# LN2 of the linear half normalised by GpSimd instead of VectorE

## The chip, the cores and the metric

The kernel runs on one core of a Trainium2 chip. The metric is the device time of one execution in microseconds (us). Three runs of the kernel before took 2517.84, 2518.53 and 2527.41 us; the median is 2518.53 us.

## The reference, cut to what matters

The input x has 8 batches of 1024 tokens with 256 features. Four residual blocks follow each other: linear attention, a gated recurrent block (called ffn), softmax attention, and the same ffn once more. Ahead of each block stands a layer norm without weights.

```python
def _layernorm(x, axis=-1, eps=1e-05):
    m = jnp.mean(x, axis=axis, keepdims=True)
    v = jnp.var(x, axis=axis, keepdims=True)
    return (x - m) / jnp.sqrt(v + eps)

x = x + linear_attention(_layernorm(x), Wq, Wk, Wv, Wo)
x = x + ffn(_layernorm(x), wf, uf, ..., in_c)
x = x + softmax_attention(_layernorm(x), Wq, bq, ..., bo)
x = x + ffn(_layernorm(x), wf, uf, ..., in_c)
```

The ffn runs over the 8 batches as its time steps (the linear half carries a state of 1024 x 256 from one batch to the next) and needs its layer norm's output for the gates and for a product with wo. LN1 is the norm ahead of an attention, LN2 the one ahead of an ffn.

## The kernel before, in words

The work is cut into two phases: phase 1 is the linear half (linear attention and its ffn), phase 2 the softmax half. Each is a pipeline over the batches. A stage has 144 steps, numbered k, and in a stage b three batches are in work: the norm of batch b + 2 (LN1) and the projections of batch b + 1, the attention of batch b itself, and for batch b - 1 the output product, LN2, and the gates of the ffn. Every engine's program is a loop over the same steps, written by hand; each engine runs its list in order, and semaphores tie the engines to one another. So the order around LN2 is fixed by the step numbers in each engine's `fill` and, for GpSimd, by the order of calls at lines 1795 to 1812.

In the linear half the attention of a batch goes in 8 chunks of 128 tokens, 18 steps each. TensorE makes the own scores of a chunk (`own_scores`, L615), VectorE masks them in four pieces (`own_mask`, L1404) and takes the running sum (`sum_in`, L1414), TensorE makes the chunk's product (`chunk_out`, L657 and L667), ScalarE copies it, TensorE turns it (`chunk_turned`, L675), and VectorE divides by the denominator (`take_chunk`, L1422 to L1424). The next chunk's own scores wait for that.

Beside it lies the work of batch b - 1. VectorE adds the attention's output to the residual tile XR (L1579), makes LN2's statistics (L1583) in steps 26 to 33, and from them mean, variance and, by Newton steps, the reciprocal root (`newton`, L1286 to L1301) in steps 34 to 40. In steps 45, 47, 48 and 50 it normalises XR into XN, two tiles of 128x256 at a time (`normalise`, L1444). GpSimd takes each pair of tiles as it comes and subtracts the part that bf16 holds, which leaves the low part XL (`ln_low`, L1792). At step 54 TensorE waits for all four pairs of low parts and turns the tiles, high parts first (`turn_part`, L549); ScalarE and VectorE copy the turned tiles out (L1088, L1397), and the product with wo (L569) and the gates (L583) follow.

VectorE's other work there is `phi` for the batch b + 1 (L1434, L1435), at steps 13, 22, 37 and 42. GpSimd's list in a stage is: low part of the attention's output (`chunks_low`), the split of the first half of the queries into even and odd heads (`split_q`, L1742), LN2's part, the second `split_q`, LN1 of batch b + 2 (which GpSimd normalises itself, L1771, except for the first two batches), `chunks_low` and the low part of the state (`state_low`, L1707).

SP's queue loads the next batch's residual into XR once LN2 has read the tile (`load_residual` waits for the semaphore ln_norm1), and stores the product with wo behind it.

Which engine normalises is told by `by_vector`; `layer_norm` on GpSimd reads it too. Where `by_vector` is false, GpSimd first waits for a semaphore that says that the statistics are there:

```python
if not by_vector(phase, which, b):
    pool.wait_ge(sem[f"stat{which}_{phase}"], b + 1)
...
for c in range(4):
    if not by_vector(phase, which, b):
        normalise(phase, which - 1, src, c)
        if c:
            ln_low(phase, done, c - 1)
...
ln_low(phase, done, 3)
```

Of the kernel before, what the change touches and what calls it, by code (L numbers as in the profile page):

```python
# [13 lines left out]
B, T, D = 8, 1024, 256  # L14
# [102 lines left out]
def by_vector(phase, which, b):  # L117

    if phase == 1:
        return which == 2 or b < 2  # L120
    return (which, b) in ((1, 0), (2, B - 1))


# [4 lines left out]
def turned_before(phase, which, b):  # L128
    n = NORMS.index((phase, which, b))
    return KT * (TURNS.index(NORMS[n - 1]) + 1) if n else 0  # L130


def mixer_kernel(nc, x, weights, cols, rows, key_rows, masks, out):
    with ExitStack() as ctx:
# [6 lines left out]
        sem = {}  # L141
# [125 lines left out]
        def pair(t, c):  # L267
            return t[:, 2 * c:2 * c + 2, :].rearrange("p n d -> p (n d)")
# [8 lines left out]
        def batch_in(b):  # L277
            return 0 <= b < B
# [967 lines left out]
        def _(dve):  # L1246
            w = Counts()
            def step(instruction):
                instruction.then_inc(sem["dve_step"], 1)
                dve.wait_ge(sem["dve_step"], w.next("dve_step"))  # L1250
# [30 lines left out]
            def newton(which, n):  # L1281

                rs = RS[:, which, :]
                if n == 0:
                    for t in range(NT):
                        i = dve.bn_aggr(MV[:, which, t, :], ST[:, t, :])  # L1286
                    step(i)
                elif n == 1:
                    step(dve.tensor_scalar(VE[:, :], MV[:, which, :, 1], LN_EPS, None, ALU.add))
                elif n == 2:  # L1290
                    step(dve.tensor_scalar(rs.bitcast(I32), VE[:, :].bitcast(I32), 1, None, ALU.logical_shift_right))
                elif n == 3:
                    step(dve.tensor_scalar(rs.bitcast(I32), rs.bitcast(I32), -1.0, float(0x5F3759DF),
                                           ALU.mult, ALU.add))
                elif n % 3 == 1:
                    step(dve.tensor_tensor(NY[:, :], rs, rs, ALU.mult))
                elif n % 3 == 2:
                    step(dve.scalar_tensor_tensor(out=NY[:, :], in0=NY[:, :], scalar=-0.5, in1=VE[:, :],
                                                  op0=ALU.mult, op1=ALU.mult))
                else:  # L1300
                    i = dve.scalar_tensor_tensor(out=rs, in0=NY[:, :], scalar=1.5, in1=rs, op0=ALU.add, op1=ALU.mult)  # L1301
                    step(i)
# [89 lines left out]
            def general_in():  # L1392
                dve.wait_ge(sem["g_dve"], w.next("g_dve"))
                return general_of["dve"].pop(0)[:, :]

            def turned_in(dst, part):
                dve.tensor_copy(dst[part][:, 1, :], general_in().bitcast(BF16)).then_inc(sem["xt_dve"], 1)  # L1397
# [30 lines left out]
            def phi(nb, r):  # L1428
                n = 4 * nb + r
                dve.wait_ge(sem["sp_log"], n + 1)  # L1430
                if r % 2 and nb >= 2:
                    dve.wait_ge(sem["pv_done"], NT * (nb - 1))
                t = QK[:, r % 2, :]
                step(dve.tensor_scalar(t, t, 0.0, PHI_EPS, ALU.max, ALU.add))  # L1434
                dve.tensor_tensor(KF[nb % 2][:, r // 2, :] if r % 2 else t, t, U, ALU.add).then_inc(sem["phi_done"], 1)  # L1435
                if nb == 0 and r % 2 == 0:
                    dve.wait_ge(sem["phi_done"], n + 1)
                    for odd in range(2):
                        i = dve.tensor_scalar(QH[0][odd][r // 2], t, even_odd[:, odd:odd + 1], None, ALU.mult)
                    i.then_inc(sem["q_split"], 1)  # L1440
# [7 lines left out]
            def plain_values_in(nb, c):  # L1448
                if c == 0 and nb >= 2:
                    dve.wait_ge(sem["pv_done"], NT * (nb - 1))  # L1450
                dve.tensor_copy(V[nb % 2][:, 2 * c:2 * c + 2, :].rearrange("p n (h v) -> p n h v", v=HV)[:, :, :, 0:HD],
                                general_in().rearrange("p (n h v) -> p n h v", n=2, v=HD)
                                ).then_inc(sem["v_ready1"], 1)
# [107 lines left out]
            def fill(b, k):  # L1561
                nb, pb, fb = b + 1, b - 1, b + 2
                if batch_in(nb):
                    if k in (3, 5):
                        turned_in(XT1, (k - 3) // 2)
                    places = (27, 29, 39, 41) if nb else (14, 16, 39, 41)
                    if k in places:
                        plain_values_in(nb, places.index(k))
                    if k in (13, 22, 37, 42):
                        phi(nb, (13, 22, 37, 42).index(k))  # L1570
                if batch_in(pb):
                    if k in (15, 17):
                        turned_in(XT2, (k - 15) // 2)
                    if k in (19, 21, 23, 25):
                        c = (k - 19) // 2
                        bank = general_in()
                        if c == 0:
                            dve.wait_ge(sem["x2_in1"], 16 * (pb + 1))
                        dve.tensor_tensor(pair(XR, c), bank, pair(XR, c), ALU.add).then_inc(sem["x3_done1"], 1)  # L1579
                    if 26 <= k < 34:  # L1580
                        if k == 26:
                            dve.wait_ge(sem["x3_done1"], 4 * (pb + 1))
                        i = dve.bn_stats(ST[:, k - 26, :], XR[:, k - 26, :])  # L1583
                        if k == 33:
                            step(i)
                    if 34 <= k < 41:
                        for n in range(2 * (k - 34), min(2 * (k - 34) + 2, NEWTON)):
                            newton(1, n)
                    if k in (45, 47, 48, 50):
                        if k == 45:  # L1590
                            dve.wait_ge(sem["xt_dve"], turned_before(1, "ln2", pb))
                        normalise(1, XR, (45, 47, 48, 50).index(k))
                    if k in (56, 58):
                        turned_in(XT2, (k - 56) // 2)
                    if k in (88, 106, 124, 142):
                        gates(1, (k - 88) // 18)
                if batch_in(fb):
                    at = k + 48 if fb == 1 else k
                    if 62 <= at < 70:
                        if at == 62:  # L1600
                            dve.wait_ge(sem["xa_full1"], 16 * (fb + 1))
                        i = dve.bn_stats(ST[:, at - 62, :], XA[:, at - 62, :])
                        if at == 69:
                            step(i)
                    if at == 70 and fb == 0:
                        set_constants()
                    if 70 <= at < 77:
                        for n in range(2 * (at - 70), min(2 * (at - 70) + 2, NEWTON)):
                            newton(0, n)
                        if at == 76:  # L1610
                            dve.sem_inc(sem["stat1_1"], 1)
                    if by_vector(1, 1, fb) and at == 77:
                        if turned_before(1, "ln1", fb):
                            dve.wait_ge(sem["xt_dve"], turned_before(1, "ln1", fb))
                        for c in range(4):
                            normalise(0, XA, c)
                if b == -2 and k == 80:
                    split_weights(0, 0, [QK[:, r, :] for r in range(2)], 0)
                if b == -2 and k == 81:
                    set_rows()  # L1620
                if b == 0:
                    if k == 46:
                        set_mask_rows()
                    if k in (81, 86, 99, 104):
                        split_weights(8, 4, WS, 2, ((81, 86, 99, 104).index(k),))
                    if k in (117, 135):
                        set_state(k == 117, k == 135)

            for s in STAGES:
                b, k = s // BATCH, s % BATCH  # L1630
# [34 lines left out]
            for s in STAGES:  # L1665
                b, k = s // BATCH, s % BATCH
# [246 lines left out]
```

## Time and profile before

| what | value |
|---|---|
| median of 3 runs | 2518.53 us |
| the profiled execution | 2519.05 us, span 2517.2 us |
| TensorE busy (matmul) | 2119.3 us, 84% of the span |
| VectorE busy | 1696.5 us, 67% |
| ScalarE busy | 1264.0 us, 50% |
| GpSimd busy | 773.3 us, 31% |
| mean granted TensorE clock | 0.938 |

Start times below count from the start of the span. Phase 1 fills about the first 1060 us. In the rows PE is TensorE, DVE VectorE, ACT ScalarE and POOL GpSimd; an L with a number is the line of the kernel. A timeline row tells the start, the duration, engine, line, operation and tiles, and in brackets how long the engine sat idle before it and what ended that. `x8` means that eight such instructions in a row are merged.

### The profile page before, as it was taken

How to read it: one execution, taken by the hardware profiler on the slowest of the kernel's cores; microseconds unless marked ns; L12 is line 12 of the kernel's file. 1: busy time of each engine (PE TensorE's matmuls, PEld its weight loads, DVE VectorE, ACT ScalarE, POOL GpSimd, SP SyncE). 2: the span in 40 equal slices, each digit the busy share in tenths (PEclk: the TensorE clock that was granted, in tenths of full speed). 3: DMA queues.
4: the chain of work that ended last, by engine and by line, in shares of the span. 5: the costliest groups of instructions: out<-in, count | busy, mean ns of one | idle time of the engine just before them, and what ended most of it. 6: DMA issues, size and time to landing. Idle time of an engine off the chain costs nothing.

```text
span 2517.2 us, 58448 instructions
## 1 busy us (share of the span) xinstructions
PE 2119.3 (84%) x24737; PEld 1214.4 (48%) x24838; DVE 1696.5 (67%) x3770; ACT 1264.0 (50%) x2040; POOL 773.3 (31%) x654
## 2 busy tenths in 40 slices
PE   4678888979798885669789999999999999998953
PEld 2556555656556553334345455444544545444432
DVE  7666565665646454447878888787887887777337
ACT  3323434242434221215666676766677666766723
POOL 1234141423332011162425254243452432412110
PEclk9879999999999997878999999999999999999987
DMA  4001010101101011143323134141331412213063
GB/s 148 18 18 58 29 51 18 52 25 45 43 10 52 2 52 55 47 136 108 93 75 114 51 79 135 42 123 58 85 119 44 120 50 77 77 36 106 31 234 134
DMA packets 131540, 179.28 MB, mean 71 GB/s; under 512 B 9120, under 2 KB 95136, under 8 KB 131280
## 3 DMA queue, kind: packets, MB, share of 16 engines
q1 hardware_dynamic: 129104, 175.02, 22.6%
q8 instruction: 196, 3.21, 0.5%
q10 hardware_dynamic: 2176, 0.52, 0.1%
q14 instruction: 64, 0.52, 0.1%
HBM read 97.40 MB, written 77.59 MB: 70 GB/s over the span
## 4 chain that ended last, share of the span: by engine, by line
PE 64%; DVE 23%; ACT 7%; issue 4%; POOL 2%; DMA 0%; SPq 0%; DVEq 0%; POOLq 0%; ACTq 0%
PE general L897 11%; PE general L583 10%; PE out_of_heads L771 9%; DVE maxima L1462 8%; PE scores L726 6%; PE general L569 4%; PE general L908 4%; PE general L549 3%; PE turned_scores L740 3%; PE out_of_heads L657 3%; PE out_of_heads L667 2%; PE scores L615 2%; PE general L557 2%; PE out_of_heads L791 1%; PE scores L675 1%
## 5 line engine op out<-in xcount | busy, mean ns | idle before, releaser
L1462 DVE TENSOR_REDUCE maxima<-scores 128x1 f32<-128x512 f32 (+3 forms) x1536 | 796.1, 552 | 228.5 <-PE scores L702 117.2
L1095 ACT ACTIVATE probs_turned<-turned_scores 128x512 f32<-128x512 f32 x1152 | 680.0, 601 | 353.5 <-PE turned_scores L702 180.0
L726 PE MATMUL scores<-k_stacks,q_stacks 59*128 59x512 bf16 (+3 forms) x1536 | 444.7, 335 | 59.8 <-DVE maxima L1462 54.0
L740 PE MATMUL turned_scores<-q_stacks,k_stacks 61*128 61x512 bf16 (+3 forms) x1536 | 436.5, 329 | 9.4 <-ACT probs_turned L1095 9.4
L726 PEld LDWEIGHTS scores<-k_stacks,q_stacks 59*128 59x128 bf16 x1536 | 124.0, 94 | 286.8 <-DVE maxima L1462 220.0
L1792 POOL TENSOR_TENSOR ln_low<-ln 128x512 bf16<-128x512 f32 x128 | 140.8, 1107 | 278.5 <-DVE ln L1444 278.5
L1771 POOL TENSOR_SCALAR ln<-x_for_attention,ln_mean_var,ln_rstd 128x256 f32<-128x256 f32 x104 | 129.0, 1251 | 184.7 <-DVEq L1551 96.8
L1023 ACT ACTIVATE gate_tanhs<-general,feature_vectors 128x512 f32<-128x512 f32 x96 | 66.0, 687 | 204.6 <-PE general L583 200.3
L1707 POOL TENSOR_TENSOR state_low<-state_doubled,state_high 128x2048 bf16<-128x2048 f32 x14 | 57.0, 4069 | 363.0 <-ACT state_high L1029 363.0
L1063 ACT COPY values_odd_and_heads_out<-out_of_heads 128x512 f32<-128x512 f32 x64 | 37.4, 585 | 240.2 <-PE out_of_heads L667 238.5
L771 PE MATMUL out_of_heads<-probs_turned,values 128*17 128x512 f32 (+3 forms) x1536 | 154.5, 498 | 0.0
L771 PE MATMUL out_of_heads<-probs_turned,values_odd_and_heads_out 128*17 128x512 f32 (+3 forms) x1536 | 152.2, 491 | 1.3 <-ACT probs_turned L1095 1.3
L1422 DVE TENSOR_SCALAR reciprocals<-scores 128x16 f32<-128x16 f32 x64 | 11.1, 173 | 208.7 <-PE scores L675 208.7
L740 PEld LDWEIGHTS turned_scores<-q_stacks,k_stacks 61*128 61x128 bf16 x1536 | 125.7, 94 | 51.7 <-ACT probs_turned L1095 18.8
L897 PE MATMUL general<-ln_turned_high,w_high 64*128 64x512 bf16 (+1 forms) x596 | 123.3, 379 | 26.1 <-ACT values L1157 11.4
L702 PE MATMUL scores<-mask_scores,identity_halves_swapped 64*128 64x128 bf16 (+1 forms) x640 | 134.2, 210 | 0.0
L702 PE MATMUL scores<-mask_scores,identity 64*128 64x128 bf16 (+1 forms) x640 | 134.1, 210 | 0.0
L702 PE MATMUL turned_scores<-mask_turned,identity 64*128 64x128 bf16 (+1 forms) x640 | 132.0, 206 | 0.0
L702 PE MATMUL turned_scores<-mask_turned,identity_halves_swapped 64*128 64x128 bf16 (+1 forms) x640 | 132.0, 206 | 0.0
L897 PE MATMUL general<-ln_turned_low,w_high 64*128 64x512 bf16 (+1 forms) x599 | 124.3, 378 | 0.1
L897 PE MATMUL general<-ln_turned_high,w_low 64*128 64x512 bf16 (+1 forms) x600 | 123.5, 378 | 0.0
L569 PE MATMUL general<-w_high,ln_turned_high 128*128 128x256 bf16 x384 | 107.4, 280 | 18.3 <-DVE ln_turned_low L1397 10.0
(262 smaller groups left out, 5322.4 us busy)
## 6 DMA issues: line engine op xcount, KB each, us to landing
x_after_attention<-x_residual SPq DMA_DIRECT2D x16, 1024.0 KB, 5.2
x_times_wo<-x_wo_out SPq DMA_DIRECT2D x64, 256.0 KB, 2.2
q_stacks<-q_stack SPq DMA_DIRECT2D x64, 256.0 KB, 4.6
k_stacks<-k_stack SPq DMA_DIRECT2D x64, 256.0 KB, 4.8
x_for_attention<-in_x SPq DMA_DIRECT2D x8, 1024.0 KB, 5.4
x_residual<-in_x SPq DMA_DIRECT2D x8, 1024.0 KB, 5.4
x_for_attention<-x_after_attention SPq DMA_DIRECT2D x8, 1024.0 KB, 5.4
ffn_h<-x_times_wo SPq DMA_DIRECT2D x32, 256.0 KB, 5.9
```

The costliest lines, as they stand in the source:

```text
L569: mm = pe.matmul(bank[:, n * D:(n + 1) * D], src[xp][:, k, at], W[wp][:, m, k, :], start=(i == 0), stop=(i == len(todo) - 1))
L583: mm = pe.matmul(bank[:, :], W[wp][:, m, k, e * P:(e + 1) * P], src[xp][:, k, c * CH:(c + 1) * CH], start=(n == 0), stop=(n == len(todo) - 1))
L702: return pe.matmul(columns[:, first:last + 1:step, :], eye, m, start=False, stop=(n == 1))
L726: mx = pe.matmul(bank_s[:, first * P:(first + tiles) * P], QS[at_s:at_s + QROWS, r, i * P:(i + 1) * P], KS[at_s:at_s + QROWS, r, k0 * P:(k ...
L740: ex = pe.matmul(bank_t[:, first * P:(first + tiles) * P], KS[at_t:at_t + KROWS, r, j * P:(j + 1) * P], QS[at_t:at_t + KROWS, r, i0 * P:(i ...
L771: mm = pe.matmul(OB[half][32 * g:32 * g + HV, at:at + tiles * P], values[:, j, HV * h:HV * (h + 1)], PR[:, (HEADS * unit + g) % SLOTS, fir ...
L897: return pe.matmul(bank[:, :], W[wp][rows_, m, k, e * P:(e + 1) * P], src[xp][rows_, k, c * CH:(c + 1) * CH], start=start, stop=stop)
L908: return pe.matmul(bank[:, tile * D:(tile + 1) * D], src[xp][rows_, k, t0:t0 + P], W[wp][rows_, m, k, :], start=start, stop=stop)
L1095: nc.scalar.activation(PR[:, s % SLOTS, :], TB[s % 2][:, :], ACT.Exp).then_inc(sem["ex_taken"], 1)
L1462: r = dve.tensor_reduce(MP[:, gg % 2, g, at:at + 1], max_bank[m][:, first * P:(first + tiles) * P], AX.X, ALU.max)
L1771: i = pool.tensor_scalar(XN[:, t, :], src[:, t, :], MV[:, which, t, 0:1], RS[:, which, t:t + 1], ALU.subtract, ALU.mult)
L1792: pool.tensor_tensor(pair(XL, c), pair(XN, c), top(pair(XN, c)), ALU.subtract).then_inc(sem[f"ln_low{phase}"], 1)
```

## The change

In phase 1 LN2 of batches 0 to 6 is normalised by GpSimd; batch 7 stays with VectorE, and so does all of phase 2. VectorE raises the semaphore stat2_1 at step 40, behind the last Newton step, and leaves out its four calls of `normalise` where GpSimd makes them. GpSimd's `layer_norm` waits for that semaphore and then runs eight tensor_scalar and four ln_low, in the order shown above.

```diff
 def by_vector(phase, which, b):
 
     if phase == 1:
-        return which == 2 or b < 2
+        return b == B - 1 if which == 2 else b < 2
     return (which, b) in ((1, 0), (2, B - 1))
 
...
                     if 34 <= k < 41:
                         for n in range(2 * (k - 34), min(2 * (k - 34) + 2, NEWTON)):
                             newton(1, n)
-                    if k in (45, 47, 48, 50):
+                        if k == 40:
+                            dve.sem_inc(sem["stat2_1"], 1)
+                    if k in (45, 47, 48, 50) and by_vector(1, 2, pb):
                         if k == 45:
                             dve.wait_ge(sem["xt_dve"], turned_before(1, "ln2", pb))
                         normalise(1, XR, (45, 47, 48, 50).index(k))
```

## Rows read from the trace of the kernel before

**Rows 1.** The page's part 4: share of the chain that ended last.
```profile
PE 64%; DVE 23%; ACT 7%; issue 4%; POOL 2%; DMA 0%; SPq 0%; DVEq 0%; POOLq 0%; ACTq 0%
```
**Rows 2.** Chain in order of time, batch 2's stage: start us, us, what.
```profile
441.71 0.69 DVE probs_turned L1404
442.44 1.91 PE out_of_heads L657 x32
...
450.12 0.57 PE general L549 x8
...
457.16 1.00 PE out_of_heads L657 x32
```
**Rows 3.** Timeline of VectorE, the same stage.
```profile
438.44 0.17 DVE L1301 SCALAR_TENSOR_TENSOR ln_rstd<-ln_newton,ln_rstd 128x8 f32<-128x8 f32 x1
...
439.84 0.68 DVE L1434 TENSOR_SCALAR qk_block<-qk_block 128x1024 f32<-128x1024 f32 x1
440.56 1.23 DVE L1435 TENSOR_TENSOR q_stacks<-qk_block,ffn_h 128x1024 f32<-128x1024 f32 x1
...
442.65 4.83 DVE L1444 TENSOR_SCALAR ln<-x_residual,ln_mean_var,ln_rstd 128x256 f32<-128x256 f32 x8
447.92 0.17 DVE L1422 TENSOR_SCALAR reciprocals<-scores 128x16 f32<-128x16 f32 x1 [0.43 <-PE scores L675]
```
**Rows 4.** Timeline of GpSimd, that stage and the next two.
```profile
411.80 5.67 POOL L1742 TENSOR_SCALAR probs_turned<-qk_block,mask_even_odd 128x1024 f32<-128x1024 f32 x2 [7.29 <-DVE qk_block L1435]
443.46 1.14 POOL L1792 TENSOR_TENSOR ln_low<-ln 128x512 bf16<-128x512 f32 x1 [26.00 <-DVE ln L1444]
...
447.57 1.04 POOL L1792 TENSOR_TENSOR ln_low<-ln 128x512 bf16<-128x512 f32 x1 [0.23 <-DVE ln L1444]
...
559.26 1.13 POOL L1792 TENSOR_TENSOR ln_low<-ln 128x512 bf16<-128x512 f32 x1 [26.01 <-DVE ln L1444]
...
675.92 1.14 POOL L1792 TENSOR_TENSOR ln_low<-ln 128x512 bf16<-128x512 f32 x1 [26.00 <-DVE ln L1444]
```
**Rows 5.** Timeline of GpSimd, an LN1 of phase 2, first and last row.
```profile
1119.34 4.83 POOL L1771 TENSOR_SCALAR ln<-x_for_attention,ln_mean_var,ln_rstd 128x256 f32<-128x256 f32 x4
...
1130.96 2.03 POOL L1792 TENSOR_TENSOR ln_low<-ln 128x512 bf16<-128x512 f32 x2
```
**Rows 6.** Timelines of VectorE and GpSimd at the hand-over of an LN1.
```profile
467.11 0.17 DVE L1301 SCALAR_TENSOR_TENSOR ln_rstd<-ln_newton,ln_rstd 128x8 f32<-128x8 f32 x1
...
467.44 4.83 POOL L1771 TENSOR_SCALAR ln<-x_for_attention,ln_mean_var,ln_rstd 128x256 f32<-128x256 f32 x4 [13.19 <-DVEq L1611]
```
**Rows 7.** Chain in order of time, an ln_low that TensorE waits for.
```profile
1072.37 1.05 POOL ln_low L1792
...
1073.55 0.48 PE general L549 x3
```
**Rows 8.** Timelines of GpSimd and VectorE, weight splits beside an LN1.
```profile
125.47 1.65 POOL L1771 TENSOR_SCALAR ln<-x_for_attention,ln_mean_var,ln_rstd 128x256 f32<-128x256 f32 x1
127.11 1.89 POOL L1771 TENSOR_SCALAR ln<-x_for_attention,ln_mean_var,ln_rstd 128x256 f32<-128x256 f32 x1
...
125.13 0.90 DVE L1367 CAST w_high<-ln_turned_high 128x1024 bf16<-128x1024 f32 x1
```
**Rows 9.** Batch 6's stage: VectorE's timeline, then the chain in order of time.
```profile
889.11 0.17 DVE L1301 SCALAR_TENSOR_TENSOR ln_rstd<-ln_newton,ln_rstd 128x8 f32<-128x8 f32 x1
...
895.62 0.16 DVE L1422 TENSOR_SCALAR reciprocals<-scores 128x16 f32<-128x16 f32 x1
...
893.96 1.11 PE scores L675 x4
...
897.81 0.57 PE general L549 x8
```
**Rows 10.** Stretches: us, busy of PE, PEld, DVE, ACT, POOL, PEclk, DMA share, GB/s.
```profile
444.00:446.00 2.00, 2.00 (x41) 1.28 (x33) 2.00 (x3) 0.00 (x0) 1.74 (x2) 0.50 0.00 0
...
564.90:568.32 3.42, 3.42 (x47) 3.19 (x48) 0.69 (x1) 0.49 (x1) 3.42 (x2) 0.50 0.87 283
```

## The prediction, made blind

> **What bounds the kernel now.** I read the page's chain of waits first, for the whole span: TensorE carries 64% of it and VectorE 23%, while GpSimd carries 2% [rows 1]. So GpSimd has room, and the question is not how much work it gets, but when that work ends. The change touches the linear half alone, so next comes the chain in order of time over one stage of that half, the stage that finishes batch 2 (the kernel runs six such stages, finishing batches 0 to 5, and a shorter seventh for batch 6) [rows 2]. The reader should see there that around LN2 the chain goes through VectorE's last own_mask, then TensorE's chunk product (442.44), the heads' turn and the next own scores (no row of their own here), and then TensorE's turn of LN2's output at 450.12. VectorE's eight normalisations are not in this chain. VectorE's timeline says why [rows 3]: they run from 442.65 to 447.48, and the next instruction, the reciprocal's input at 447.92, still waited 0.43 us for TensorE. GpSimd's timeline [rows 4] shows the third actor: it idles 26.00 us until the first normalised tile, then follows VectorE with four ln_low subtractions, the last ending at 447.57 + 1.04 = 448.61, which is 1.5 us before TensorE asks for it. So today LN2 arrives just in time.
>
> **The change part by part.**
>
> *Removed from VectorE:* eight tensor_scalar of 128x256 in each of seven stages, 4.83 us each stage [rows 3]. In six stages they lie wholly beside TensorE's chunk product and heads' turn: the 0.43 us wait behind them is what is left of that cover, so taking them away saves nothing. I cost it at 0. In the seventh stage the chain does lead through them, as there is no phi work before; but what follows there waits for GpSimd anyway (below), so 0 again.
>
> *Added to GpSimd:* the same eight, each 1.2 us. Eight of them with four ln_low, in the order that the new code takes, are what GpSimd already does for LN1, and where nothing disturbs it this runs from 1119.34 to 1130.96 + 2.03 = 1132.99, that is 13.65 us [rows 5].
>
> *When it starts:* behind the new signal after VectorE's last Newton step. LN1's hand-over has the same form: that step begins at 467.11, and GpSimd's first tile at 467.44, so 0.33 us [rows 6]. GpSimd is free by then (its last work ended at 411.80 + 5.67 = 417.47, [rows 4]).
>
> *When TensorE sees it:* from the end of an ln_low to the turn that waits for it, 1073.55 - (1072.37 + 1.05) = 0.13 us [rows 7].
>
> *What the two engines do to each other:* meanwhile VectorE runs phi for the last K block (tensor_scalar 0.68, tensor_tensor 1.23, [rows 3]), which the trace of before never shows beside GpSimd's normalise. The nearest rows are the weight splits beside LN1 [rows 8]: there two of GpSimd's tiles took 1.65 and 1.89 us instead of 1.21 (4.83 for four, [rows 6]), so 1.1 us late in all, and VectorE's cast took 0.90 where phi's tensor_scalar, of the same shape, takes 0.68. GpSimd's delay here is between 0 (it could win each time) and 1.1 us; I take 0.6, as phi brings a little over half of the VectorE work that stood beside those tiles. VectorE's 0.2 us or so would delay own_mask and the chunk product, but TensorE will be waiting behind that anyway: 0. The signal itself is one instruction more on VectorE, inside the 0.33 us; in batch 7's stage, where nobody takes it, 0 to 0.3 us, taken as 0.1 and left out of the sum.
>
> By the Trainium skill (SBUF — State Buffer, "Who interferes with whom") the shared port pair is an exclusive lock and the second comer blocks for the whole instruction. The row of the cast beside GpSimd's normalise agrees only in part: it lost 0.22 us, less than a tile. By the rule the time would be that of the third rival.
>
> *The stall, stage by stage.* From the start of the last Newton step to the turn there will be 0.33 + 13.65 + 0.6 + 0.13 = 14.71 us. Now there are 450.12 - 438.44 = 11.68 [rows 2, 3], so TensorE stands 3.0 us longer; six stages, 18.2 us. In the seventh there is no phi, so 14.11 us against 897.81 - 889.11 = 8.70 [rows 9]: 5.4 us. Sum 23.6 us.
>
> *Does the delay stay?* Behind the turn the chain is TensorE's output product and chunk products back to back (457.16 is one of them, [rows 2]) and everything VectorE and ScalarE do later hangs on these, so I let it through whole. Who else waits: split_q of the second Q half is queued behind LN2 on GpSimd and would end near 459 instead of 454; its reader is the next stage's own scores, and GpSimd had 13.19 us idle before its next LN1 [rows 6]: 0. On SP, the load of the next residual waits for the last normalised tile, some 4 us later than now, and the stores of x·wo queue behind it; the residual is read a third of a stage later and the stores' data come from behind the same turn: 0. No DMA is added.
>
> *TensorE's clock.* In the stage shown the granted clock is 0.50 at 444 to 446 (the level of 1.2 GHz) after TensorE had stood idle [rows 10], and a chunk product takes 1.91 us there against 1.00 at full clock [rows 2]. In one stage of the six the low level lasted on through the turn (0.50 at 564.90 to 568.32, [rows 10]) and that stage is longer: 675.92 - 559.26 = 116.66 us against 559.26 - 443.46 = 115.80 from first ln_low to first ln_low [rows 4]. A new stall of 3 to 5 us just ahead of dense work may bring the low level there in more stages. Bounds: nothing, or about 3 us a stage (three pieces of dense work, each 0.9 us dearer as that chunk product is), 21 us. I take 1 us a stage, near the row of the stage where it happened: 7 us.
>
> Total: 23.6 + 7 = 30.6 us. The profiled execution took 2519.05 us (span 2517.2), half a microsecond above the median of the runs (2518.53), so the two are the same for this purpose; the forecast is 2549 us, 1.2% slower.
>
> **The rivals.** *No loss* (the other side): GpSimd's LN2 is in place before the turn. It decides by GpSimd's price per tile: with 4 x 1.04 us of ln_low the eight tiles would have to take at most 11.68 - 0.33 - 0.13 - 4.16 = 7.1 us, 0.88 us each. Then only the seventh stage changes, where VectorE's reciprocal step (895.62) no longer queues behind the tiles but follows the heads' turn (893.96 + 1.11 = 895.07, [rows 9]), a gain of 0.5 us: 2518 us. Against it: the same form is 1.2 us in [rows 5], with nothing beside it. By the Trainium skill (GPSIMD Engine Reference, "Engine selection") GpSimd is roughly at line rate for one input, by which this rival would hold; the 1.2 us rows against VectorE's 0.6 (4.83 for eight) speak against that. 4%.
>
> *Swallowed in part:* TensorE's later waits for VectorE (it stood idle before 442.44) take up the delay, as VectorE runs ahead during the stall. It needs VectorE's own late work to be independent of TensorE; own_mask and phi are not, but some of it (statistics of the next x) is. If half of the 23.6 us went and no clock was lost: 2531 us. 7%.
>
> *Full lock:* each of phi's two instructions waits a whole tile and GpSimd in turn waits 0.68 + 1.23 us for them, as VectorE's tiles and ln_low alternate now. GpSimd then ends 1.3 us later than in my sum, in six stages: 7.8 us more, 2557 us. 12%.
>
> My own case, 2549, has 77%; within it the clock (0 to 21 us) and the contention (0 to 1.1 us a stage) give 2539 to 2567.
>
> **How the numbers follow.** A measurement of this kernel can tell about 0.5% from no change, 12.6 us, so slower means above 2531. My case and the full lock lie above it whole, 89%, and half of the swallowed case, so slower 0.92; same 0.06 (the rest, and most of no loss); faster 0.02, as no row offers 12.6 us: even without GpSimd's delay the gain is 0.5 us. The range is 2533 to 2564: it takes in my case but for its extreme clock, and the full lock at its forecast.
>
> **What the profile after would show.** Right: 56 normalisations more on GpSimd, 1.2 us each, out of x_residual in the linear half, starting about 0.3 us behind the last Newton step; TensorE's turn of ln waiting for GpSimd's ln_low some 3 us in six stages and 5.4 in the seventh; VectorE idle where its tiles stood. A stage grows from 115.8 to about 119 or 120 us. Wrong: the turn starts 11.7 us behind the Newton step as now (no loss), or stages grow less than the stall (swallowed), or the own_mask before the chunk product moves by over 2 us (full lock), or the low clock after the turn costs far more than 1 us a stage.

## The result and the profile after

The changed kernel takes 2548.68 us (median of 4 runs, 2546.0 to 2554.91) against 2522.69 us (2517.84 to 2527.41) of the kernel before beside it: a ratio of 1.0107, 95% interval 1.0075 to 1.0139. That is 26 us or 1.1% slower; 2549 us, 30.6 us slower, had been forecast. That the two times nearly meet is in part luck: the forecast added its loss to 2518.53 us, and the kernel before took 2522.69 us here, so a base 4.2 us too low made up for a loss 4.6 us too high.

First the page's part 4 of the changed kernel, the chain of the whole span, against [rows 1].

```profile
PE 60%; DVE 22%; ACT 6%; issue 6%; POOL 5%; DMA 0%; DVEq 0%; SPq 0%; POOLq 0%; ACTq 0%
```

GpSimd's share rises from 2% to 5%, TensorE's falls from 64% to 60%. GpSimd has come onto the chain. Where, the chain in order of time shows for batch 2's stage (start us, us, what), against [rows 2].

```profile
446.01 0.18 DVE ln_rstd L1301
...
446.34 5.67 POOL ln L1773 x4
452.01 1.01 POOL ln_low L1794
453.01 2.41 POOL ln L1773 x2
455.42 1.01 POOL ln_low L1794
456.43 2.41 POOL ln L1773 x2
458.84 0.06 POOL ln_low L1794
458.90 0.90 issue
459.79 1.06 POOL ln_low L1794
...
460.89 0.64 PE general L549 x8
...
465.38 3.44 PE general L569 x30
```

VectorE's last own_mask, the chunk product and the heads' turn, which led to the turn of LN2 before, have left the chain: it goes from the last Newton step straight through GpSimd's whole LN2. From the Newton step to the turn there are 460.89 - 446.01 = 14.88 us, where [rows 2, 3] had 11.68. TensorE's waits in that stretch (what waited, for whom: us, times, longest) name the new one; the first was there before.

```profile
PE out_of_heads L657 <- DVE probs_turned L1404: 6.1, 1, 6.1
PE general L549 <- POOL ln_low L1794: 3.3, 1, 3.3
```

VectorE's timeline of the same stretch, against [rows 3]: the tiles are gone, and the reciprocal step waits 4.73 us for TensorE instead of 0.43. What was taken off VectorE turned into waiting.

```profile
447.53 0.68 DVE L1434 TENSOR_SCALAR qk_block<-qk_block 128x1024 f32<-128x1024 f32 x1
448.24 1.46 DVE L1435 TENSOR_TENSOR q_stacks<-qk_block,ffn_h 128x1024 f32<-128x1024 f32 x1
...
455.38 0.17 DVE L1422 TENSOR_SCALAR reciprocals<-scores 128x16 f32<-128x16 f32 x1 [4.73 <-PE scores L675]
```

GpSimd's timeline at the first tile of this stage and of the next gives the length of a stage, against [rows 4].

```profile
446.34 1.22 POOL L1773 TENSOR_SCALAR ln<-x_residual,ln_mean_var,ln_rstd 128x256 f32<-128x256 f32 x1 [21.30 <-DVEq L1590]
...
565.84 1.23 POOL L1773 TENSOR_SCALAR ln<-x_residual,ln_mean_var,ln_rstd 128x256 f32<-128x256 f32 x1 [21.30 <-DVEq L1590]
```

119.50 us, where [rows 4] had 115.80: 3.7 us more, of which 3.2 are the later turn (14.88 against 11.68 us from the Newton step). And batch 6's stage, in the chain, against [rows 9]:

```profile
911.87 4.84 POOL ln L1773 x4
...
925.59 1.05 PE general L549 x8
```

Here nothing disturbs GpSimd (4.84 us for four tiles), and the turn comes 13.72 us behind its first tile, so some 14.05 behind the Newton step; it was 8.70. A stretch of that stage (us; busy of PE, PEld, DVE, ACT, POOL; PEclk, the granted clock; DMA share, GB/s) shows that TensorE had the low clock all along up to the turn:

```profile
911.00:925.00 14.00, 7.44 (x102) 5.42 (x102) 3.81 (x11) 0.96 (x2) 13.13 (x12) 0.50 0.02 5
```

Where the linear half ends, the two traces can be laid side by side: VectorE's tiles of batch 7, which both kernels have, start at 986.79 before (first fence, chain) and 1013.64 after (second, timeline).

```profile
986.79 3.47 DVE ln L1444 x6
```

```profile
1013.64 3.47 DVE L1444 TENSOR_SCALAR ln<-x_residual,ln_mean_var,ln_rstd 128x256 f32<-128x256 f32 x6
```

The linear half is 26.9 us longer up to there, which is the whole of the measured loss. The two profiled executions differ by 31.3 us (2550.37 against 2519.05); the other 4.4 lie in the softmax half, which the change doesn't touch, and are of the size by which runs of one kernel differ.

### The profile page after: what moved, and what is told of

It reads as the page before. It is cut to its first block, busy times and chain, and to the rows that moved or that the text cites. A ratio compares the mean times of both kernels' runs of the same rounds, so it can differ in the third digit from the quotient of the medians.

```text
span 2548.4 us, 58462 instructions
## 1 busy us (share of the span) xinstructions
PE 2130.9 (84%) x24737; PEld 1226.7 (48%) x24838; DVE 1663.5 (65%) x3714; ACT 1264.0 (50%) x2040; POOL 843.5 (33%) x710
## 4 chain that ended last, share of the span: by engine, by line
PE 60%; DVE 22%; ACT 6%; issue 6%; POOL 5%; DMA 0%; DVEq 0%; SPq 0%; POOLq 0%; ACTq 0%
PE general L897 11%; PE out_of_heads L771 9%; PE general L583 8%; DVE maxima L1462 7%; PE scores L726 6%; PE general L569 4%; PE general L908 4%; PE general L549 3%; POOL ln L1773 3%; PE turned_scores L740 3%; PE out_of_heads L657 2%; PE out_of_heads L667 2%; PE scores L615 2%; PE general L557 2%; PE out_of_heads L791 1%
## 5 line engine op out<-in xcount | busy, mean ns | idle before, releaser
L1773 POOL TENSOR_SCALAR ln<-x_residual,ln_mean_var,ln_rstd 128x256 f32<-128x256 f32 x112 | 140.8, 1269 | 210.4 <-DVEq L1590 149.3
L1764 POOL CAST maxima_parts<-maxima 128x16 bf16<-128x16 f32 x64 | 10.6, 198 | 356.8 <-DVE maxima L1469 356.8
L1088 ACT COPY ln_turned_high<-general 128x1024 bf16<-128x1024 bf16 x48 | 48.9, 1019 | 157.3 <-PE general L549 157.3
```

The costliest lines, as they stand in the source:

```text
L1773: i = pool.tensor_scalar(XN[:, t, :], src[:, t, :], MV[:, which, t, 0:1], RS[:, which, t:t + 1], ALU.subtract, ALU.mult)
```

## The experiments

The theory is *lateness*: the loss is the time by which GpSimd's last ln_low ends behind the moment at which TensorE would turn LN2, stage by stage, with the low clock behind the stall on top. Its rivals are *sharing* (GpSimd's tiles and VectorE get in each other's way, so the loss goes with the number of tiles on GpSimd), *relief* (VectorE's freed time is worth something that the stall hides), and, for the smaller terms, contention and clock.

**Three pairs on GpSimd, one on VectorE (pool3), and two and two (pool2).** The same edit with ON_POOL = 3 or 2. VectorE raises a semaphore of its own, which GpSimd waits for before its last ln_low.

```diff
-                    if k in (45, 47, 48, 50) and by_vector(1, 2, pb):
+                    if k in (45, 47, 48, 50) and (by_vector(1, 2, pb) or (45, 47, 48, 50).index(k) >= ON_POOL):
...
+                if shared:
+                    for c in range(ON_POOL):
+                        normalise(phase, which - 1, src, c)
+                        if c:
+                            ln_low(phase, done, c - 1)
+                    ln_low(phase, done, ON_POOL - 1)
+                    for c in range(ON_POOL, 4):
+                        pool.wait_ge(sem["ln_part"], (4 - ON_POOL) * b + c - ON_POOL + 1)
+                        pool.sem_inc(sem["ln_norm1"], 1)
+                        ln_low(phase, done, c)
```

Expected of pool3:

> GpSimd normalises three of the four pairs of LN2's tiles, VectorE the fourth (batches 0 to 6). Lateness theory (the loss is the time by which GpSimd's last ln_low ends behind the moment at which TensorE wants to turn): GpSimd's LN2 shrinks from 14.5 us by one pair, 2.4 us, to 12.1; with 0.33 us to start and 0.13 us to be seen the turn comes 12.6 us behind the Newton step, against 11.7 where nothing is late (8.7 in batch 6's stage, where it would come at 11.8). So 6 x 0.9 + 3.1 = 8.5 us over the kernel before, a few us of clock on top: 8 to 13 us. Sharing theory (the loss comes from GpSimd's tiles and VectorE getting in each other's way, in proportion to the tiles): three quarters of the 26 us, 20 us.

Measured: 2533.83 us against 2522.8, ratio 1.0045 (1.0028 to 1.0062), 11 us. TensorE's wait at the turn in batch 2's stage of pool3:

```profile
PE general L550 <- POOL ln_low L1807: 0.8, 1, 0.8
```

0.8 us is left of 3.3. Expected of pool2:

> GpSimd normalises two of the four pairs, VectorE the other two. Lateness theory: GpSimd's LN2 takes 5.7 + 4.1 = 9.8 us, the turn could come 10.2 us behind the Newton step, before TensorE wants it at 11.7; only batch 6's stage is late, by under 1 us. So no loss: 0 to +2 us over the kernel before, and TensorE's wait for ln_low at the turn is gone in six stages. Sharing theory: half of the 26 us, +13 us.

Measured: 2519.0 us against 2522.8, ratio 0.9989 (0.9979 to 0.9998). There is no loss. GpSimd's timeline in batch 2's stage of pool2, and the turn in its chain:

```profile
438.32 5.90 POOL L1774 TENSOR_SCALAR ln<-x_residual,ln_mean_var,ln_rstd 128x256 f32<-128x256 f32 x4 [21.30 <-DVEq L1591]
444.20 4.03 POOL L1807 TENSOR_TENSOR ln_low<-ln 128x512 bf16<-128x512 f32 x4
```

```profile
449.90 0.57 PE general L550 x8
```

GpSimd is done at 448.23, and the turn comes 1.7 us later, led to by TensorE's own chain. With 4, 3 and 2 pairs on GpSimd the loss is 26, 11 and less than nothing: it follows the lateness, and not the number of tiles (20 and 13 us by the sharing theory for 3 and 2 pairs, both outside the measured intervals). Sharing falls.

**Nobody normalises (nobody).**

```diff
-                        normalise(1, XR, (45, 47, 48, 50).index(k))
+                        if pb == B - 1:
+                            normalise(1, XR, (45, 47, 48, 50).index(k))
+                        else:
+                            dve.sem_inc(sem["ln_norm1"], 1)
```

> The kernel before, but LN2 of batches 0 to 6 in the linear half is not normalised at all: VectorE only raises the semaphore at the same places, and GpSimd's ln_low and TensorE's turn work on what lies in the tile. What is left is the saving on VectorE, without GpSimd's price. Lateness theory: VectorE's tiles lie off the chain in six stages, and only batch 6's stage gains 0.5 us, so 0 to -2 us against the kernel before. Relief theory (VectorE's 4.8 us a stage are worth something that the stall now hides): the chain shortens by 1 us or more in each of seven stages, -7 to -30 us.

Measured: 2520.83 us against 2522.8, ratio 0.9995 (0.9985 to 1.0004): no difference that can be told, and the interval leaves at most 4 us of gain. VectorE's timeline at the reciprocal step of batch 2's stage shows why:

```profile
446.04 0.17 DVE L1422 TENSOR_SCALAR reciprocals<-scores 128x16 f32<-128x16 f32 x1 [5.18 <-PE scores L675]
```

All that VectorE no longer does is a longer wait for TensorE. In this kernel the change had nothing to win on VectorE, whatever it cost on GpSimd. Relief falls.

**phi out of GpSimd's way (after_phi66).** The changed kernel with one number more:

```diff
-                    if k in (13, 22, 37, 42):
-                        phi(nb, (13, 22, 37, 42).index(k))
+                    if k in (13, 22, 37, 66):
+                        phi(nb, (13, 22, 37, 66).index(k))
```

> The changed kernel with phi for the last K block moved on VectorE from step 42 to step 66, so that it no longer runs beside GpSimd's LN2. Lateness theory with contention as a term of it: GpSimd's first four tiles take 4.84 us again instead of 5.67, the turn comes 0.8 us sooner in six stages, so -5 us against the changed kernel (+22 over the kernel before). TensorE's chunk product comes 2 us sooner too, but TensorE then waits that much longer at the turn, which is worth nothing. Theory that VectorE's chain (own_mask behind phi) is what counts in the changed kernel as well: 2 us a stage, -12 us against the changed kernel.

Measured: 2550.46 us, ratio 1.0113 (1.0098 to 1.0128) over the kernel before; beside the changed kernel's 2548.68 that is no gain. Expected had been 5 us, and this miss needed a cause. GpSimd's timeline in batch 2's stage and at the start of the next, then the chain from the turn, of after_phi66:

```profile
444.24 4.83 POOL L1773 TENSOR_SCALAR ln<-x_residual,ln_mean_var,ln_rstd 128x256 f32<-128x256 f32 x4 [21.30 <-DVEq L1590]
...
563.83 1.22 POOL L1773 TENSOR_SCALAR ln<-x_residual,ln_mean_var,ln_rstd 128x256 f32<-128x256 f32 x1 [21.31 <-DVEq L1590]
```

```profile
457.95 1.05 PE general L549 x8
...
460.09 1.89 PE general L549 x16
...
462.99 3.56 PE general L569 x30
```

The contention did go: four tiles take 4.83 us instead of 5.67. But the stage is 119.59 us, no shorter than 119.50, so 0.8 us came back behind the turn. Some 0.55 of it shows at once: from the turn to the product with wo there are 5.04 us (457.95 to 462.99), against 4.49 in the changed kernel (460.89 to 465.38). The stretches of the two kernels show what differs (us; busy of PE, PEld, DVE, ACT, POOL; PEclk; DMA share, GB/s); first after, then after_phi66, both around the turn:

```profile
460.00:462.00 2.00, 1.10 (x16) 1.09 (x16) 0.00 (x0) 0.45 (x1) 2.00 (x2) 0.88 0.85 230
462.00:464.00 2.00, 1.63 (x17) 1.38 (x15) 1.29 (x2) 0.87 (x2) 2.00 (x2) 0.50 0.83 291
464.00:466.00 2.00, 1.91 (x15) 1.68 (x14) 1.45 (x3) 0.70 (x1) 2.00 (x1) 0.77 0.00 0
```

```profile
456.00:458.00 2.00, 0.05 (x1) 0.06 (x2) 0.00 (x0) 0.00 (x0) 2.00 (x3) 0.65 0.34 83
458.00:460.00 2.00, 1.83 (x16) 1.57 (x16) 0.13 (x1) 0.98 (x1) 2.00 (x1) 0.50 0.98 338
460.00:462.00 2.00, 1.91 (x17) 1.92 (x18) 1.16 (x2) 0.87 (x2) 2.00 (x2) 0.50 0.29 103
462.00:464.00 2.00, 2.00 (x13) 1.60 (x13) 1.99 (x4) 0.17 (x1) 1.54 (x1) 0.65 0.03 8
```

In the changed kernel the clock falls to 1.2 GHz during the turn, after the 3.3 us wait. In after_phi66 the chunk product comes sooner, TensorE waits longer for GpSimd (4.7 us), and the clock falls already before the turn and stays low through it. That was a theory at this point, so it was tried.

**TensorE kept busy in the wait (after_busy, after_phi66_busy).** Matmuls without use are put ahead of the wait, 13 in the first kernel and 20 in the second.

```diff
+                        bank = general_for(("act", "dve")[n], ("xt_act", "xt_dve")[n])
                         if k == 54:
+                            for _ in range(13 if pb < B - 1 else 0):
+                                pe.matmul(bank[:, :], W[0][:, Q_, 0, 0:P], XT2[0][:, 0, 0:CH], start=True, stop=True)
                             pe.wait_ge(sem[f"ln_low{phase}"], 4 * norms_to(phase, "ln2", pb))
-                        turn_part(XN, XL, part, n, general_for(("act", "dve")[n], ("xt_act", "xt_dve")[n]))
+                        turn_part(XN, XL, part, n, bank)
```

> The changed kernel with 13 matmuls of 128x128 by 128x512 that compute nothing of use, put on TensorE where it waits for GpSimd's LN2 in batches 0 to 6; their results are overwritten by the turn. At full clock they take some 2.8 us and fit into the 3.3 us wait. In the changed kernel's trace the clock falls to half for about 3.4 us just at the turn. Clock theory (about 0.5 to 0.9 us a stage of the loss is the low clock behind the stall): the clock stays up at the turn, the stage shrinks by 0.5 to 0.9 us, -3 to -6 us against the changed kernel (2545 or a little under). Stall alone: the turn still comes 14.9 us behind the Newton step and nothing is gained, 0.

Measured: 2547.32 us against 2523.26 of the kernel before, ratio 1.0096 (1.0081 to 1.0111). By time alone this can't be told from the changed kernel's 1.0107. By the trace it can; chain and stretches of after_busy at the same turn:

```profile
458.20 0.64 PE general L549 x8
...
461.87 3.44 PE general L569 x30
```

```profile
458.00:460.00 2.00, 1.15 (x18) 0.98 (x19) 0.70 (x2) 1.01 (x1) 2.00 (x2) 1.00 0.93 311
460.00:462.00 2.00, 1.64 (x22) 1.46 (x23) 1.56 (x3) 1.01 (x1) 2.00 (x2) 1.00 0.49 162
```

The clock is 1.00 and the turn takes 3.67 us to the product instead of 4.49. The stage, from GpSimd's first tile to the next stage's, is 118.96 us (443.63 to 562.59) against 119.50, so 0.5 us of the 0.8 stay. For the second kernel:

> The same with 20 such matmuls in the kernel that also has phi at step 66. That kernel's turn came 14.05 us behind the Newton step instead of 14.88, but its stages were no shorter. Clock theory (the 0.83 us of less contention were lost again because TensorE's longer wait at the turn lets the clock fall for longer): with TensorE busy in the wait the gain shows, stages of 118.2 us or less instead of 119.6, -8 us against the changed kernel, some 2541 us. If something else ate the gain (GpSimd's or VectorE's later work), stages stay at 119 us or more.

Measured: 2541.58 us, ratio 1.0081 (1.0064 to 1.0097), 8.9 us below after_phi66. GpSimd's timeline at the first tiles of batches 3 and 4:

```profile
559.75 1.23 POOL L1776 TENSOR_SCALAR ln<-x_residual,ln_mean_var,ln_rstd 128x256 f32<-128x256 f32 x1 [21.31 <-DVEq L1593]
...
676.73 2.43 POOL L1776 TENSOR_SCALAR ln<-x_residual,ln_mean_var,ln_rstd 128x256 f32<-128x256 f32 x2 [21.30 <-DVEq L1593]
```

That stage is 116.98 us, and two others took as long; the one before it took 118.4 us, and the first, with a late turn, 120.0. So the gain of less contention was there and had been eaten by TensorE's clock; with useless work in the wait it shows. (In two of the six stages the clock was low when the useless matmuls began, they outlasted the wait, and the turn came 1.9 and 3.1 us late.)

The stage shrank by 2.6 us, more than the 1.4 that the turn gives back (3.67 us to the product instead of 5.04). Most of the rest lies at a second place, LN1's turn later in the stage: from there to the next L569 TensorE takes 16.7 us instead of 17.9. The stretch there, first of after_phi66, whose turn is at 640.61, then of after_phi66_busy, whose turn is at 635.14:

```profile
644.00:648.00 4.00, 3.93 (x24) 2.92 (x25) 1.64 (x3) 2.31 (x3) 4.00 (x2) 0.57 0.00 0
635.00:652.00 17.00, 12.14 (x138) 7.97 (x136) 8.65 (x15) 13.55 (x16) 8.16 (x3) 1.00 0.00 1
```

In the stages of 116.98 us the clock stays up there as well, in the one of 118.4 us it doesn't. Why useless work at one turn should keep the clock up at the other was not tried.

**Versions that beat both (before_phi66, pool2_phi66).** The runs point to two things: the chunk product, not LN2, sets when TensorE wants the turn, and phi stands ahead of the own_mask that the product waits for; and half of LN2 on GpSimd costs nothing. So phi moves to step 66 in the kernel before, and in pool2.

> The kernel before with only phi moved from step 42 to step 66, so VectorE normalises as before. VectorE's last own_mask comes 1.9 us sooner, and with it the chunk product, the heads' turn and TensorE's turn of LN2; VectorE's tiles start 1.9 us sooner too and end as the heads' turn does. If that chain sets the stage: six stages of 113.8 us instead of 115.7, -11 us against the kernel before (0.45%). If ln_low or VectorE's tiles come next on the chain: -3 us or nothing.

Measured: 2508.47 us against 2523.26, ratio 0.9943 (0.9929 to 0.9958), 15 us faster.

> Half of LN2 on GpSimd, half on VectorE, and phi at step 66. GpSimd's part could be ready 9.4 us behind the Newton step, and TensorE's chain reaches the turn about 9.6 us behind it, so lateness costs nothing and VectorE has 2 to 3 us of room behind its tiles: -11 to -13 us against the kernel before, as good as or a little better than phi moved alone. If GpSimd's share is late again at the earlier turn: -5 us.

Measured: 2502.05 us, ratio 0.9919 (0.9903 to 0.9934), 21 us faster. The chunk product and the turn of batch 2's stage, first in before_phi66, then in pool2_phi66:

```profile
434.48 1.91 PE out_of_heads L657 x32
...
441.67 0.57 PE general L549 x8
```

```profile
434.51 1.91 PE out_of_heads L658 x32
...
441.59 0.63 PE general L550 x8
```

In this stage both reach the turn some 9.3 us behind the Newton step instead of 11.7 (9.2 to 10.2 over all stages), and in both the stages are 112 to 115 us long. Over the linear half the two traces come out alike; the second is the faster by 6 us in the medians, but the two intervals overlap, so that it is faster at all is not certain. Both gained more than the 11 to 13 us expected. The traces point to the clock: TensorE waits 3.9 us ahead of the chunk product in before_phi66, against 5.8 in the kernel before, and at the heads' turn the clock is up again; that turn takes 0.66 us instead of 1.12. The stretches of that turn, first before, then before_phi66:

```profile
446.00:448.00 2.00, 1.79 (x10) 0.99 (x6) 1.57 (x4) 0.96 (x2) 1.57 (x2) 0.50 0.02 4
438.00:440.00 2.00, 1.08 (x10) 0.61 (x6) 1.93 (x6) 0.86 (x2) 1.54 (x3) 1.00 0.01 4
```

That this is what the extra gain is made of was not tried by itself.

## Why the prediction was right

- *Removed work worth nothing.* Held: without any normalising at all the time stayed as it was (0.9995). Behind the wait of 0.43 us in [rows 3] there was only more waiting.
- *When GpSimd starts.* 446.34 - 446.01 = 0.33 us, as read from LN1's hand-over [rows 6].
- *How long it takes.* 13.65 us undisturbed plus 0.6 for phi were forecast, 14.5 came (446.34 to 460.85): the contention term was 0.83 us, inside its bounds of 0 to 1.1. It falls on GpSimd, whose first four tiles took 5.67 us; VectorE's tensor_tensor lost 0.23 (1.46 us against 1.23) and its tensor_scalar nothing. So the full lock did not come about: VectorE lost far less than a tile of 1.22 us, and GpSimd 0.83 us instead of 0.68 + 1.23. By the Trainium skill (SBUF — State Buffer, "Who interferes with whom") the second comer blocks for the whole of the other's instruction; for this pair the trace doesn't agree, and the measurement decides. For VectorE's tiles beside ln_low it nearly does (last section).
- *The stall.* 14.88 us from the Newton step to the turn against 14.71 forecast, 14.05 against 14.11 in batch 6's stage. TensorE's wait in that stage is 3.8 us and not the 5.4 forecast; its own work ahead of the turn ran at the low clock shown above and came later too. Six times 3.2 and 5.4 make 24.6 us of the 26.9 that the linear half grew.
- *The delay stays.* It does: the stage shown grew by 3.7 us, more than the turn came late. The rival that swallows part of it falls. Nor do the others that come later weigh: in either trace no engine waits for split_q, and neither it nor a DMA is on the linear half's chain after the first load of x.
- *The clock.* 7 us were forecast, about 2.3 us are left for it (26.9 - 24.6). The mechanism is right, as the clock falls around the turn in all seven stages, and the term was too large: the low clock at the turn costs 0.8 us from the turn to the product with wo, of which 0.5 us a stage stay, by after_busy. The profiled execution of before had one long fall in one stage [rows 10] that it was set against, and the changed kernel doesn't have that one; it has another, in batch 6's stage. So the forecast loss of 30.6 us stands 3.7 above the 26.9 of the two traces: 4.7 too much for the clock, 1.0 too little for the stall.
- *No loss* would have come true only with GpSimd's price per tile below 0.88 us. It is 1.2 us, as forecast; in [rows 5] VectorE was not idle beside it, as the prediction has it, but ran reductions, which cost GpSimd nothing. The Trainium skill's line that GpSimd is roughly at line rate for one input (GPSIMD Engine Reference, "Engine selection") doesn't hold here: VectorE's tile takes 0.36 us where GpSimd's tensor_scalar runs beside it in pool2 (1.45 for four). The 0.60 us that the prediction set against it has waits for GpSimd in it (see the last section).

```profile
442.53 1.45 DVE L1445 TENSOR_SCALAR ln<-x_residual,ln_mean_var,ln_rstd 128x256 f32<-128x256 f32 x4
```

## What to carry to other kernels

Before work is moved to an idle engine, compare not its busy share but the time from the event that releases the work to the moment at which its result is wanted; here 11.7 us of room met 14.5 us of work. Where the room is short, split the work between the two engines so that it just fits: half of it cost nothing. And look for what sets the moment itself: moving one instruction pair out from ahead of the wait that TensorE really sat in was worth 15 us, on the same engines.

## What the runs showed of the hardware that was not expected

- A stall of TensorE cost more than its length here. After 3.3 us of waiting the granted clock fell to 1.2 GHz during the very work that had waited, and the longer wait of after_phi66 brought a longer low spell, which ate 0.8 us of gain in each stage. Matmuls without use in the wait kept the clock at 2.4 GHz through the wait in four of the six stages and gave 8.9 us back (2550.46 to 2541.58). The length of the wait alone doesn't tell whether the clock falls: in batch 2's stage of pool3 it was low behind the turn (454.42) after a wait of only 0.8 us.

```profile
455.00:458.00 3.00, 2.75 (x27) 2.48 (x25) 1.29 (x2) 1.51 (x2) 3.00 (x2) 0.50 0.39 139
```

- GpSimd's tensor_scalar beside VectorE's phi is delayed itself (5.67 us instead of 4.84 for four tiles) and hardly delays VectorE (tensor_tensor 1.46 instead of 1.23 us, tensor_scalar not at all). VectorE's one-input tiles delay it as well: in pool2 the tile of GpSimd beside them took 1.49 us instead of 1.22 (first row below). With the two-input ln_low on GpSimd it is the other way about. In [rows 3] eight tiles of VectorE take 4.83 us; five of them take 0.40 each, and the three that begin while an ln_low runs take 1.12 to 1.13. The second row is one of these, begun 0.16 us after the ln_low of 443.46 in [rows 4]; it ends at 444.75, 0.15 us behind that ln_low, so it waited for nearly the whole of it.

```profile
442.74 1.49 POOL L1774 TENSOR_SCALAR ln<-x_residual,ln_mean_var,ln_rstd 128x256 f32<-128x256 f32 x1
```

```profile
443.62 1.13 DVE L1444 TENSOR_SCALAR ln<-x_residual,ln_mean_var,ln_rstd 128x256 f32<-128x256 f32 x1
```
